# Feed-forward input: high and low weight parts side by side in one stationary tile

## The diff under test

The stationary tile of the feed-forward input holds the high part of Win in its first 64 columns and the low part in the other 64. Four products of this tile with x2T_hi give high by high in the lower 64 partitions and low by high in the upper 64; four products of its high half with x2T_lo add to the lower partitions only. ScalarE copies the upper half from PSUM to a new tile, s_cross. VectorE then adds the lower half, the bias and s_cross twice, once for each half of s_ffn. In VectorE's list of a step this comes after the first transpose of q and before the transposes of the probabilities.

```diff
-        wi = [sb(f"wi_{n}", [P, KC, 2, M], F32R) for n in ("hi", "lo")]
+        wi = sb("wi", [P, KC, 2, M], F32R)
+        s_cross = sb("s_cross", [P, TOK])
...
-                    (wi[part][:, :, :, :], wi_raw[:, :, :].unsqueeze(2).to_broadcast([P, KC, 2, M])),
+                    (wi[:, :, part, :], wi_raw[:, :, :]),
...
@@ ScalarE: relus @@
-                    wait_block(act, s_ready, 1, b)
+                    wait_block(act, s_ready, TILES, b)
...
-            def ffn_input_biased(b, s_sb=s_ffn):
+            def ffn_cross_copied(b):
 
                 wait_block(act, f_done, 1, b)
-                if s_sb is s_ffn:
-                    wait_block(act, h_ready, 2, b - 1)
-                nc.scalar.activation(s_sb[:, :], ps[:, BANK_XT + 1, 0:TOK], ACT.Identity,
-                                     bias=bi_col[:, 0:1]).then_inc(s_ready, 1)
+                wait_block(act, s_ready, TILES, b - 1)
+                nc.scalar.copy(s_cross[0:M, :], ps[M:2 * M, BANK_XT + 1, 0:TOK]).then_inc(s_cross_copied, 1)
...
@@ VectorE @@
+            def ffn_input_summed(b, s_sb=s_ffn):
+
+                wait_block(dve, s_cross_copied, 1, b)
+                if s_sb is s_ffn:
+                    wait_block(dve, h_ready, 2, b - 1)
+                for half in range(2):
+                    nc.vector.scalar_tensor_tensor(out=s_sb[M * half:M * half + M, :], in0=ps[0:M, BANK_XT + 1, 0:TOK],
+                                                   scalar=bi_col[0:M, 0:1], in1=s_cross[0:M, :], op0=ALU.add,
+                                                   op1=ALU.add).then_inc(s_ready, 1)
...
@@ VectorE: step @@
                     turn(s, q_done, q_col, BANK_S, q_turned, [0])
+                if live(s - 3):
+                    ffn_input_summed(s - 3)
                 if live(s - 1):
                     turn_probs(s - 1)
...
@@ VectorE: tail @@
                 turn_probs_half(f, 1)
+                ffn_input_summed(d)
                 turn_v_rows(f)
...
                 add_out(d, 1)
+                ffn_input_summed(e)
                 relus_rest(e, 0, h_ffn, s_ffn)
+                ffn_input_summed(f, last_s)
                 relus_rest(f, 1, last_h, last_s)
...
@@ TensorE: ffn_input @@
-                for n, (a, w) in enumerate(PASSES):
-                    for c in range(KC):
-                        last = nc.tensor.matmul(ps[:, BANK_XT + 1, 0:TOK],
-                                                wi[w][:, c].rearrange("p a m -> p (a m)"), x2T[a][:, c, :],
-                                                start=(n + c == 0), stop=(n == 2 and c == KC - 1))
+                for n, c in [(HI, c) for c in range(KC - 1)] + [(LO, c) for c in range(KC)] + [(HI, KC - 1)]:
+                    if n == HI:
+                        last = nc.tensor.matmul(ps[:, BANK_XT + 1, 0:TOK], wi[:, c].rearrange("p a m -> p (a m)"),
+                                                x2T[HI][:, c, :], start=(c == 0), stop=(c == KC - 1))
+                    else:
+                        nc.tensor.matmul(ps[0:M, BANK_XT + 1, 0:TOK], wi[:, c, HI, :], x2T[LO][:, c, :],
+                                         start=False, stop=False)
```

More of the change, by code:

```diff
@@ L246, in preln_block @@
         f_done = sem("f_done")
+        s_cross_copied = sem("s_cross_copied")
         s_ready = sem("s_ready")
@@ L753, in step @@
                 if live(s - 3):
-                    ffn_input_biased(s - 3)
+                    ffn_cross_copied(s - 3)
                     relus(s - 3, 0)
@@ L782, in tail @@
                 outputs_hi(e)
-                ffn_input_biased(d)
+                ffn_cross_copied(d)
                 wait_block(act, p_turned, TILES, f)
@@ L799, in tail @@
                 g_high(d)
-                ffn_input_biased(e)
+                ffn_cross_copied(e)
                 copy_hi(f, x2T_done, x2T[HI], x2T_hi, BANK_S)
                 relus(e, 0)
-                ffn_input_biased(f, last_s)
+                ffn_cross_copied(f)
                 relus(f, 0, last_h, last_s)
@@ L1037, in relus_rest @@
             def relus_rest(b, n_block, h_sb, s_sb):
-                wait_block(dve, s_ready, 1, b)
+                wait_block(dve, s_ready, TILES, b)
                 if h_sb is h_ffn:
@@ L1318, in step @@
                 if live(s - 3):
-                    ffn_input(s - 3, (xT_split, 2, s), (k_turned, TILES, s - 1), (s_ready, 1, s - 4))
+                    ffn_input(s - 3, (xT_split, 2, s), (k_turned, TILES, s - 1), (s_ready, TILES, s - 4))
                 if live(s):
                     q_product(s, 1)
-                    up_product(s, lat, lat_split, wk, BANK_XT, k_done, (s_ready, 1, s - 3), (xT_split, 2, s))
+                    up_product(s, lat, lat_split, wk, BANK_XT, k_done, (s_ready, TILES, s - 3), (xT_split, 2, s))
                     up_product(s, lat_v_rows, latv_split, wv, BANK_O, v_done, (o_evacuated, TILES, s - 2), (v_turned, TILES, s - 1))
@@ L1341, in tail @@
                 x2T_transposes(d, out_tok[1], BANK_OT, (out_summed, TILES, d - 1))
-                ffn_input(d, (k_turned, TILES, f), (s_ready, 1, d - 1))
+                ffn_input(d, (k_turned, TILES, f), (s_ready, TILES, d - 1))
                 out_product(e, 0, (s_centered, TILES, f))
@@ L1358, in tail @@
                 hidden_sums(d, (x2T_split, 2, d))
-                ffn_input(e, (s_ready, 1, d))
+                ffn_input(e, (s_ready, TILES, d))
                 ffn_output(d, None)
                 x2T_transposes(f, last_xn2, BANK_S, (x1_ready, TILES, f))
-                ffn_input(f, (s_ready, 1, e))
+                ffn_input(f, (s_ready, TILES, e))
                 hidden_sums(e, (out_summed, TILES, d))
```

## What the kernel has to compute

```python
x = x + attn(layernorm(x))            # x: (4, 2048, 512), 16 heads, attention over the heads of one token
# feed-forward, M = 64, INNER = 16
s = einsum('btd,dm->btm', layernorm(x), Win) + bin_
h = relu(s[..., None] * W1 + b1)
g = einsum('btmh,mh->btm', h, W2) + b2
x = x + einsum('btm,md->btd', g, Wout) + bout
```

## The kernel as it stood

| what | before |
|---|---|
| time, median of 3 | 851.09 us |
| time of the profiled execution | 848.84 us |
| its span | 847.0 us |
| TensorE busy | 809.3 us (96%) |
| VectorE busy | 684.2 us (81%) |
| ScalarE busy | 545.2 us (64%) |
| GpSimd busy | 617.7 us (73%) |
| share of TensorE in the chain that ended last | 89% |
| mean granted TensorE clock | 0.996 of full speed |

### Profiler output for the unedited kernel

How to read it: one execution, slowest core, us unless ns; L and a number is a source line. 1 busy time by engine, 2 the same in 40 slices (tenths; PEclk the granted TensorE clock), 3 DMA queues, 4 the chain that set the end, 5 groups by cost and what they waited for, 6 DMA issues and landing times.

```text
span 847.0 us, 26414 instructions
## 1 busy us (share of the span) xinstructions
PE 809.3 (96%) x10504; PEld 682.8 (81%) x10504; DVE 684.2 (81%) x1026; ACT 545.2 (64%) x1142; POOL 617.7 (73%) x587
## 2 busy tenths in 40 slices
PE   3889999999999999999999999999999999999795
PEld 3667888888888888888888888888888888888674
DVE  5788888888788888788888878888878888887856
ACT  5556666677666667667666766666776666675343
POOL 4688787777778777778777777877777887776831
PEclk9999999999999999999999999999999999999999
DMA  8444443444443454453345444335444334534401
GB/s 239 136 139 135 129 132 114 149 157 139 152 130 118 111 161 140 151 154 110 113 138 160 135 152 134 113 110 161 143 148 155 114 116 129 161 112 130 136 14 75
DMA packets 58597, 113.16 MB, mean 134 GB/s; under 512 B 15936, under 2 KB 32320, under 8 KB 58560
## 3 DMA queue, kind: packets, MB, share of 16 engines
q1 hardware_dynamic: 58064, 111.86, 43.4%
q10 hardware_dynamic: 496, 0.79, 0.4%
HBM read 54.41 MB, written 33.03 MB: 103 GB/s over the span
## 4 chain that ended last, share of the span: by engine, by line
PE 89%; DVE 5%; POOL 2%; ACT 1%; DMA 1%; issue 1%; SPq 0%; ACTq 0%; DVEq 0%; POOLq 0%
PE ps L1253 20%; PE ps L1190 20%; PE ps L1233 10%; PE ps L1219 7%; PE ps L1266 7%; PE ps L1135 7%; PE ps L1201 5%; PE ps L1173 5%; PE ps L1159 5%; PE ps L1280 4%; DMA x_tok<-in_L_attn_x_dram 1%; DVE k_col L835 0%; DVE v_col L835 0%; DVE h_ffn L1043 0%; POOL v_col L466 0%
## 5 line engine op out<-in xcount | busy, mean ns | idle before, releaser
L674 ACT ACTIVATE h_ffn<-s_ffn,b_col,w_col 128x256 f32<-128x256 f32 x244 | 126.7, 590 | 4.8 <-issue 2.1
L511 POOL TENSOR_TENSOR prob<-prob,p_rsum 128x512 f32<-128x512 f32 x64 | 66.6, 1061 | 84.8 <-DVE p_rsum L892 84.8
L717 ACT ACTIVATE g_parts<-ps,b_col 64x128 fp32r<-64x128 f32 x62 | 22.5, 362 | 140.4 <-PE ps L1219 139.7
L520 POOL TENSOR_TENSOR oT_lo<-o_heads,oT_hi 128x512 fp32r<-128x512 f32 x60 | 76.6, 1300 | 42.2 <-ACT oT_hi L622 42.2
L835 DVE STREAM_TRANSPOSE k_col<-ps 128x512 f32<-128x512 f32 x64 | 64.0, 1078 | 24.3 <-PE ps L1233 24.3
L466 POOL TENSOR_TENSOR q_col<-q_col,bq_col 128x1024 f32<-128x1024 f32 x32 | 77.2, 2413 | 5.4 <-DVE q_col L835 5.4
L466 POOL TENSOR_TENSOR k_col<-k_col,bk_col 128x1024 f32<-128x1024 f32 x32 | 77.5, 2421 | 0.6 <-DVE k_col L835 0.6
L466 POOL TENSOR_TENSOR v_col<-v_col,bv_col 128x1024 f32<-128x1024 f32 x32 | 77.1, 2409 | 0.4 <-DVE v_col L835 0.4
L529 POOL TENSOR_TENSOR x_res<-x_res,bo_row 128x1024 f32<-128x1024 f32 x32 | 76.9, 2402 | 0.0
L537 POOL TENSOR_TENSOR x1b<-x,bo_row 128x1024 f32<-128x1024 f32 x31 | 74.0, 2388 | 0.0
L1190 PE MATMUL ps<-wq_hi,xT_hi 128*128 128x512 f32 x256 | 72.0, 403 | 0.1
(11 more groups left out here) (155 smaller groups left out, 2131.8 us busy)
## 6 DMA issues: line engine op xcount, KB each, us to landing
x_tok<-in_L_attn_x_dram SPq DMA_DIRECT2D x32, 512.0 KB, 4.3
x_res<-in_L_attn_x_dram SPq DMA_DIRECT2D x32, 512.0 KB, 5.0
k_diag<-k_col SPq DMA_DIRECT2D x126, 128.0 KB, 2.4
o_dram<-o_quad SPq DMA_DIRECT2D x31, 512.0 KB, 2.7
o_heads<-o_dram SPq DMA_DIRECT2D x124, 128.0 KB, 3.0
out_dram<-out_tok SPq DMA_DIRECT2D x31, 512.0 KB, 3.4
p_diag<-pT SPq DMA_DIRECT2D x248, 32.0 KB, 1.9
h_ffn<-in_L_attn_Wq_dram SPq DMA_DIRECT2D x1, 1024.0 KB, 9.3
```

Source lines behind the costliest of these rows:

```text
L511: nc.gpsimd.tensor_tensor(prob[:, t], prob[:, t], p_rsum[:, t, :].unsqueeze(2).to_broadcast([P, QUAD * R, H]), ALU.mult).then_inc(p_ready, 1)
L520: nc.gpsimd.tensor_tensor(of_tile(oT[LO], t), o_heads[:, :, :, t, :], of_tile(oT[HI], t).bitcast(F32), ALU.subtract).then_inc(oT_split, 1)
L674: last = nc.scalar.activation(h_sb[:, n, :], s_sb[:, :], ACT.Relu, bias=b1_col[:, n:n + 1], scale=w1_col[:, n:n + 1])
```

## Measured

Slower: a run takes 1.4% more time than it did.

The changed kernel takes 863.29 us (median of 4 runs, 862.81 to 865.23) against 851.52 us for the kernel before on the same chip (4 runs, 850.13 to 852.35). The ratio is 1.0144, with a 95% interval of 1.0122 to 1.0166: the change makes the kernel slower by about 12 us. The profiled execution took 862.81 us, with a span of 861.0 us.

What follows compares the result with a forecast made beforehand. TensorE was taken to bound the steady part; 851 us plus 16 us for later output products plus 2 us in the tail gave 869 us. It predicted 868 us, range 858 to 875, with slower at 0.86.

Steps and rivals of the forecast that it cites:

- TensorE bounds the steady part: Steady steps, feed-forward input: eight products for twelve save about 0.48 us a step on TensorE, 14 us over 29 steps.
- The sum on VectorE delays the ReLUs: Steady step: two additions of 0.49 us each, queued behind q's first transpose, start the ReLUs 1.0 us later.
- The delay goes on: ScalarE's cast of oT_hi, then GpSimd: the first half of oT_lo is ready at 409.7 us instead of 408.7.
- TensorE has 0.5 us of slack there: Output product's first weight load: slack below the delay, so the product starts some 0.55 us later, 16 us over 29 steps.
- What TensorE saves ahead of the wait becomes waiting: TensorE ahead of the output product: the 0.48 us saved a step becomes waiting.
- The tail costs 2 us more: Tail: block e's sum stands behind 1.28 us of output additions, block f's behind e's; 2 us added.
- The way to the other side: Additions run earlier or take much less than 0.49 us, slack holds, 14 us gained: 837 us; chance of faster 0.10.

## Review

### Why the prediction was right

The main cause of the measured outcome: the change cuts 0.50 us a step from TensorE, the bounding engine, but moves the sum that the ReLUs need to VectorE, where it stands behind a transpose, so the ReLUs start 0.83 us later. In ScalarE's list the cast of the head outputs' high part (oT_hi) stands behind four ReLUs; GpSimd computes the low part (oT_lo) from it, and the output product on TensorE waits for oT_lo. TensorE is idle there for 0.61 us a step. Counted from start to start, with the overlap of neighbouring products gone and the first products 0.13 us longer, it loses 0.91 us there, and the step grows by 0.91 - 0.50 = 0.41 us, from 24.99 to 25.40. With only ScalarE's casts moved ahead of the ReLUs, the wait is gone and the changed kernel takes 838.0 us; the same move in the kernel before leaves it at 850.0 us.

The prediction was 868 us (its terms add up to 869), in a range of 858 to 875; measured were 863.3 us against 851.5. Its steps, one by one:

- TensorE bounds the steady part, and eight products for twelve save 0.48 us a step, 14 us in all, if nothing else happens. This held for the step: the products take 0.94 us instead of 1.44, and with four of them simply left out of the kernel before, the step is 0.47 us shorter. The whole kernel then took 838.0 us, 12 us less and not 14.
- The sum on VectorE delays the ReLUs by 1.0 us a step. The mechanism was right, the size too large: it was 0.83 us. I added the duration of the transpose of q (1.02 us) and twice the 0.49 us of a like instruction. The sum starts 0.87 us after the transpose's start, since the two rows overlap by 0.15 us, and the pair takes 0.91 us instead of 0.98.
- The delay goes on through the cast of oT_hi and GpSimd's oT_lo. It did, in full: 0.83 us at either.
- TensorE has 0.5 us of slack there, so the output product starts 0.55 us later than before, 16 us in all. The slack was read well: before, the first half of oT_lo is ready at 407.43 + 1.28 = 408.71 us and the first weight load stands at 409.17, 0.46 us later. Counted from the transpose of q, the load came 0.49 us later than before (414.94 - 408.99 against 409.17 - 403.71), and the step became 0.41 us longer, 11.9 us over 29 steps. What was off is the term before it, the delay.
- What TensorE saves ahead of the wait becomes waiting. This held: with twelve products put back into the changed kernel it took 865.0 us, ratio 1.0173 against 1.0144, and the listed wait for oT_lo fell from 17.5 to 3.8 us.
- The tail costs 2 us more, for the two sums behind the output additions. The traces say 2.1 us, but the term was mis-sized and the sum was right by luck: the part of the tail with the sums grew by 0.8 us, and the other 1.3 us come with a stretch of TensorE at half clock ahead of them, which the prediction did not have. With twelve products put back, that stretch ran at full clock and only the 0.8 us were left.
- The way to the other side was that the slack holds and all is gained, 837 us. It didn't happen in the change, but it is what came out, at 838.0 us, once the casts no longer stood behind the ReLUs.

The Trainium skill, page "Perfetto Trace Analysis", section "Identifying the Most-Contended Engine", advises to optimise the most contended engine first and to judge TensorE's headroom by the share of peak arithmetic that it reaches or by its weight loads' busy share. That TensorE was that engine here is shown by the run with four products left out, 12 us faster. In the change the share of its weight loads fell from 81% to 77%, and the time rose by 1.4%. The same page's section "Optimization Strategy" says to look for the gaps on that engine and for what ends them. The trace agrees with this one: the gap of 0.61 us and its releaser, oT_lo, name the cause.

### What to carry to other kernels

When work is taken off a bounding engine and put on another, follow the result of the moved work through each engine's fixed order to the next place where the bounding engine waits, and compare the delay with the slack there (here 0.83 us against 0.46, and the step grew by 0.41). An instruction that is independent of the delayed value, but stands behind its users in an in-order queue, is delayed with them; putting it ahead can turn a loss into the gain that was meant (863 to 838 us). Two neighbouring instructions of an engine can cost less than the sum of their rows, so a delay is better taken from start to start.

### What the runs showed of the hardware

- A row's duration on VectorE reaches past the start of the next one: in the changed kernel the sum starts 0.87 us after the start of a transpose of 1.02 us, and in the kernel before the transpose of q starts at 403.71 us while the reciprocal's row runs from 403.24 for 0.55 us, to 403.79.
- On TensorE a wait can cost more than its idle time: the idle time of 0.61 us ahead of the output product moved that product's start by 0.78 us against its neighbour, as the rows of the two overlap when there is no wait, and the first four products behind the wait took 1.20 us instead of 1.07.
- TensorE's granted clock fell to 0.50 (1.2 GHz) in a stretch of the tail, after waits had left the engine busy 1.57 of 3.00 us. The Trainium skill, page "TensorE: Matmul & The Clock Gate", section "What's actually happening", has the half rate as the state of an idle engine. The trace agrees in so far as the stretch stands behind a wait of 1.74 us, with the clock at 1.00 in the steady part. In the kernel before, products behind a wait of 1.26 us at the same place ran at 1.00. In the steady part the new wait of 0.61 us a step did not lower it: the granted clock was 1.00 from 100 to 790 us.
